# A graph layer with two norms: row counts of the last table store and of the norms' last transfers

### What does this kernel compute?

```python
# x: (6250, 256), src and dst: (106250,) sorted by dst, edge_attr: (106250, 64)
ei = concatenate([x[src], edge_attr], axis=-1)
core = maximum(ei @ W1 + b1, 0.0) @ W2 + b2
gate = sigmoid(ei @ Wg + bg)
agg = segment_sum(gate * core, dst, num_segments=6250)
out = agg + x
out = layernorm(out) * gamma + beta
result = layernorm(x + out)
```

### Which lines change?

The table in DRAM gets 6272 rows instead of 6250, and the store of its last tile moves all 128 rows of the slot; the last 22 rows are never gathered. In the norms the last chunk's three transfers (of x, of the sums, of the output) are each made as two, of 96 and of 10 rows, and the waits count both. What is computed is the same.

```diff
--- before.py
+++ after.py
@@ -58,7 +58,7 @@
 
 def gnn_program(nc, xT, x, src_t, dst_t, dst, eaT, w1, b1, w2, b2, wg, bg, gamma, beta, ident_d, iota_d, out):
     assert NT == XC * XCHUNKS and 0 < NREST <= P and QPG < TAIL < RING
-    node_table = nc.dram_tensor("node_table", (N, 2 * H), F32).ap()
+    node_table = nc.dram_tensor("node_table", (NT * P, 2 * H), F32).ap()
     node_sum = nc.dram_tensor("node_sum", (SUM_ROWS, H), F32).ap()
     with ExitStack() as ctx:
         def sb(name, shape, dt=F32):
@@ -264,6 +264,14 @@
                 return P, NR, slice(first, first + P * NR)
             return NREST, 1, slice(first, N)
 
+        def norm_parts(c):
+
+            first = c * P * NR
+            if c < NCHUNKS:
+                return [(slice(0, P), NR, slice(first, first + P * NR))]
+            whole = NREST // 16 * 16
+            return [(slice(0, whole), 1, slice(first, first + whole)), (slice(whole, NREST), 1, slice(first + whole, N))]
+
         @block.sync
         def _(sp):
 
@@ -315,9 +323,9 @@
                                  xT_v[:, :, (c + 2) * XN:(c + 2) * XN + n]).then_inc(x_loaded[c % 2], 16)
                 if tt == 5 and c + 1 < XCHUNKS:
                     sum_start(c + 1)
-                m = min(P, N - t * P)
+
                 sp.wait_ge(table_biased, t + 1)
-                sp.dma_start(node_table[t * P:t * P + m, :], tab_out[0:m, t % TS, :]).then_inc(table_stored[t % TS], 16)
+                sp.dma_start(node_table[t * P:(t + 1) * P, :], tab_out[:, t % TS, :]).then_inc(table_stored[t % TS], 16)
 
             sp.dma_start(gamma_b[:], gamma[None, :].to_broadcast([P, H])).then_inc(scales_loaded, 16)
             sp.dma_start(beta_b[:], beta[None, :].to_broadcast([P, H])).then_inc(scales_loaded, 16)
@@ -347,21 +355,23 @@
                 load_next(WINS - 1, 1, n=QUADS - (WINS - 1) * QPG)
 
             def load_x(c):
-                rows, R, at = norm_rows(c)
-                sp.dma_start(x_rows(c)[0:rows, 0:R, :], x[at, :].rearrange("(p r) f -> p r f", r=R)).then_inc(n_x_loaded[c], 16)
+                for rows, R, at in norm_parts(c):
+                    sp.dma_start(x_rows(c)[rows, 0:R, :], x[at, :].rearrange("(p r) f -> p r f", r=R)).then_inc(n_x_loaded[c], 16)
 
             def load_sum(c):
-                q, (rows, R, at) = c % NS, norm_rows(c)
+                q = c % NS
                 if c >= NS:
 
                     sp.wait_ge(n_stored[q], 16 * (c // NS))
-                sp.dma_start(n_sum[0:rows, q, 0:R, :], node_sum[at, :].rearrange("(p r) f -> p r f", r=R)).then_inc(n_loaded[q], 16)
+                for rows, R, at in norm_parts(c):
+                    sp.dma_start(n_sum[rows, q, 0:R, :], node_sum[at, :].rearrange("(p r) f -> p r f", r=R)).then_inc(n_loaded[q], 16)
 
             def store(c):
-                q, (rows, R, at) = c % NS, norm_rows(c)
+                q = c % NS
 
                 sp.wait_ge(n_applied, c + 1)
-                sp.dma_start(out[at, :].rearrange("(p r) f -> p r f", r=R), n_sum[0:rows, q, 0:R, :]).then_inc(n_stored[q], 16)
+                for rows, R, at in norm_parts(c):
+                    sp.dma_start(out[at, :].rearrange("(p r) f -> p r f", r=R), n_sum[rows, q, 0:R, :]).then_inc(n_stored[q], 16)
 
 
 
@@ -377,7 +387,7 @@
             sp.wait_ge(pass_open, more + 2)
             skewed([(load_sum, 1), (store, NS)])
             for q in range(NS):
-                sp.wait_ge(n_stored[q], 16 * ((NC + NS - 1 - q) // NS))
+                sp.wait_ge(n_stored[q], 16 * ((NC + NS - 1 - q) // NS + (q == NCHUNKS % NS)))
 
         @block.scalar
         def _(act):
@@ -778,7 +788,7 @@
 
                 rows, R, _ = norm_rows(c)
                 q = c % NS
-                dve.wait_ge(n_loaded[q], 16 * (c // NS + 1))
+                dve.wait_ge(n_loaded[q], 16 * (c // NS + len(norm_parts(c))))
                 for r in range(R):
                     last = nc.vector.bn_stats(n_bn[0:rows, c % 2, r, :], n_sum[0:rows, q, r, :])
                 last.then_inc(n_bn_done, 1)
@@ -848,7 +858,7 @@
 
                 rows, R, _ = norm_rows(c)
                 v = x_rows(c)[0:rows, 0:R, :]
-                dve.wait_ge(n_x_loaded[c], 16)
+                dve.wait_ge(n_x_loaded[c], 16 * len(norm_parts(c)))
                 nc.vector.tensor_tensor(v, v, beta_b[0:rows, None, :].to_broadcast([rows, R, H]), ALU.add).then_inc(n_xb_done, 1)
 
             def beta_ahead(c):
```

### Where does the old version spend its time?

The page is one execution under the profiler, slowest core; times in us unless marked ns, Lnnn a source line. Parts: engine busy times, 40 slices in busy tenths (PEclk is TensorE's granted clock), DMA queues, the critical chain, the costliest instruction groups (busy, mean ns, idle before and its releaser), DMA issues.

```text
span 1507.5 us, 37234 instructions
## 1 busy us (share of the span) xinstructions
PE 1380.0 (92%) x13612; PEld 1319.2 (88%) x13612; DVE 1134.7 (75%) x1649; ACT 1132.1 (75%) x1305; POOL 1050.5 (70%) x912
## 2 busy tenths in 40 slices
PE   6959999999999999999999999999999999999500
PEld 4749999999999999999999999999999999999500
DVE  4537777777777777777777777777777777777797
ACT  2118888888888888888888888888888888888478
POOL 1337777777777777777777777777777777777100
PEclk9979999999999999999999999999999999999855
DMA  8977777777777777777777777777777777778443
GB/s 286 339 229 219 196 196 195 195 195 196 196 195 197 196 195 196 195 196 195 195 196 195 196 196 195 195 195 195 196 195 195 196 196 196 195 196 275 152 155 138
DMA packets 125191, 303.44 MB, mean 201 GB/s; under 512 B 18924, under 2 KB 57286, under 8 KB 125045
## 3 DMA queue, kind: packets, MB, share of 16 engines
q0 software_dynamic: 76640, 227.34, 57.5%
q1 hardware_dynamic: 48229, 75.48, 16.3%
q10 hardware_dynamic: 288, 0.26, 0.1%
HBM read 274.48 MB, written 34.93 MB: 205 GB/s over the span
## 4 chain that ended last, share of the span: by engine, by line
PE 89%; DVE 5%; DMA 3%; ACT 1%; POOL 1%; issue 1%; SPq 0%; ACTq 0%; DVEq 0%; POOLq 0%
PE ps_cb L589 39%; PE ps_sb L603 16%; PE ps_hb L569 12%; PE ps_gb L578 10%; PE ps_hb L554 9%; PE ps_hb L541 4%; DVE n_sum L820 1%; DVE n_sum L807 1%; DMA node_table<-n_sum 1%; DVE n_bn L783 1%; POOL gat L883 1%; DMA x_raw<-in_xT 1%; DMA node_sum<-win_sum,sum_idx 1%; DMA gat<-node_table,src_idx 0%; DVE n_x_late L852 0%
## 5 line engine op out<-in xcount | busy, mean ns | idle before, releaser
L883 POOL DMA_INDIRECT gat<-node_table,src_idx x832 | 906.8, 1090 | 273.8 <-issue 231.9
L589 PE MATMUL ps_cb<-w_hi,h_hi 128*128 128x256 f32 x1664 | 469.2, 282 | 1.4 <-ACT ps_cb L414 1.4
L589 PE MATMUL ps_cb<-w_hi,h_lo 128*128 128x256 f32 x1664 | 468.2, 281 | 0.0
L589 PE MATMUL ps_cb<-w_lo,h_hi 128*128 128x256 f32 x1664 | 468.1, 281 | 0.0
L725 DVE SCALAR_TENSOR_TENSOR h_lo<-ps_hb,h_hi 128x1024 fp32r<-128x1024 f32 x208 | 254.7, 1225 | 180.5 <-ACT h_hi L440 180.5
L414 ACT ACTIVATE ps_cb<-b_b 128x1024 f32<-128x1024 f32 x208 | 214.1, 1029 | 197.7 <-DVE msg L695 197.7
L695 DVE TENSOR_TENSOR msg<-ps_cb,gate 128x1024 f32<-128x1024 f32 x208 | 254.7, 1224 | 101.4 <-PE ps_cb L589 101.4
L589 PEld LDWEIGHTS ps_cb<-w_hi,h_hi 128*128 128x128 f32 x1664 | 313.4, 188 | 1.9 <-ACT ps_cb L414 1.8
L589 PEld LDWEIGHTS ps_cb<-w_lo,h_hi 128*128 128x128 f32 x1664 | 313.5, 188 | 0.0
L589 PEld LDWEIGHTS ps_cb<-w_hi,h_lo 128*128 128x128 f32 x1664 | 313.1, 188 | 0.0
L699 DVE TENSOR_TENSOR m_lo<-msg,m_hi 128x1024 fp32r<-128x1024 f32 x208 | 254.9, 1225 | 23.8 <-ACT m_hi L421 23.5
(11 more groups left out here) (82 smaller groups left out, 1974.8 us busy)
## 6 DMA issues: line engine op xcount, KB each, us to landing
ea_raw<-in_eaT SPq DMA_DIRECT2D x138, 192.0 KB
gat<-node_table,src_idx POOLq DMA_INDIRECT x832
node_table<-n_sum SPq DMA_DIRECT2D x48, 256.0 KB, 6.6
n_sum<-node_sum SPq DMA_DIRECT2D x16, 384.0 KB, 3.7
out<-n_sum SPq DMA_DIRECT2D x16, 384.0 KB, 2.6
x_raw<-in_xT SPq DMA_DIRECT2D x6, 896.0 KB, 9.9
node_sum<-in_x SPq DMA_DIRECT2D x6, 896.0 KB
n_x<-in_x SPq DMA_DIRECT2D x8, 384.0 KB, 9.6
```

Source lines behind the costliest of these rows:

```text
L589: mm = nc.tensor.matmul(ps_c[:, t, :], a[:, p, t // 2, c, (t % 2) * P:(t % 2 + 1) * P], b[:, c, :], start=False, stop=(t % 2 == 1 and n == ...
L883: nc.gpsimd.indirect_dma_start(gat[:, i, t, :], None, node_table, bass.IndirectOffsetOnAxis(ap=src_idx[:, col:col + 1], axis=0)).then_inc( ...
```

### How long did it take before?

| what | before |
|---|---|
| time, median of 3 runs | 1510.84 us (1510.47 to 1515.82) |
| the profiled execution's own time | 1509.43 us |
| its span | 1507.5 us |
| PE busy | 1380.0 us (92%) |
| DVE busy | 1134.7 us (75%) |
| ScalarE busy | 1132.1 us (75%) |
| chain of waits, by engine | PE 89%, DVE 5%, DMA 3% |

### What was expected?

PE was taken to bound the kernel for most of its time, untouched by the change; 3.9 us at the table's end plus 2.3 us at the program's end gave 6.2 us, from 1510.84 to about 1504.6 us, range 1501.5 to 1508.0.

### Faster or slower?

The edit hardly moved the run time (-0.44%).

After the change the kernel takes 1504.16 us (median of 22 runs, 1500.77 to 1512.41), beside 1510.77 us for the kernel before, measured with it (median of 22, 1508.15 to 1516.32). The ratio is 0.9956, with a 95% interval of 0.9945 to 0.9968: 6.6 us less, and by the interval between 5 and 8 us.

What follows compares the result with a forecast made beforehand.

Steps and rivals of the forecast that it cites:

- PE bounds the kernel, and the change does not touch it: Whole kernel: PE bounds it for most of its time; the change acts only at two places where nothing but a DMA is awaited.
- The last table store holds the first gather and has two engines' worth of traffic: End of the table: the 106-row store holds the chain for 7.37 us; two of about three busy engines put down to it.
- With 128 rows it lands in 3.5 us, 3.9 us less: End of the table: the last store, made of 128 rows, expected at about 3.5 us as its queue is emptying, 3.9 us less.
- The gain passes to the end: Main stage: the whole stage starts earlier by the 3.9 us saved at the last table store.
- The sum of 6.2 us: Whole kernel: 3.9 us from the table store plus 2.3 us from the last output store, from 1510.84 to about 1504.6 us.
- The last output store falls from 5 us to 2.7, 2.3 us less: End of the program: 96 rows over all engines and 10 issued about 0.3 us behind take 2.7 us, 2.3 us less.
- The split loads of x and of the sums cost the chain nothing: Last chunk of the norms: splitting loads issued far ahead adds a few tenths to SyncE's waiting queue, nothing to the chain.
- The way to the other side: Main stage: moved node_sum delays gathers a tenth of a microsecond per 208 groups, about 1525 us; slower by over 0.5%: 0.03.

### Why was the prediction right, and which of its terms was off?

The measured time is 6.6 us below that of before. Its main cause is the number of DMA engines on which the two awaited transfers ran, which follows from their row counts. 106 rows ran on two engines, and 96 or 128 rows run on all or nearly all 16. That is shown from both sides: with the last table store alone made of 128 rows the kernel took 1505.27 us beside 1509.92 for the kernel before; with the same 106 rows at the same addresses sent as 96 and 10 it took 1505.58; and with 127 rows, on one engine, it took 1513.96. The DMA share while such a transfer is awaited shows the engines: 0.06 for 127 rows, 0.11 to 0.13 for the 106 rows of the output (and 0.11 from 97 to 98 us for those of the table), and 0.91 while the 96 rows of the table moved with little else. With 128 rows it was 0.56, with other loads in it.

The Trainium skill, page "DMA: Bandwidth & Descriptors", section "Why a DMA increments its semaphore by 16 and not by 1", states that a transfer runs on the largest number of engines up to 16 that divides the sizes of the slowest dimension on both sides, and gives 96 and 128 partitions as 16 engines and 127 as one. By that rule 106 is two and 10 is ten. The traces agree for 127 and for 106, by the shares just given; that 10 rows run on ten engines no trace here isolates.

- **PE bounds the kernel, and the change does not touch it.** Right. From the first gather to the end of PE's last window sum but one it took 1314.38 us before and 1314.45 after, so the earlier start is passed on in full nearly to the end of the main stage.
- **The last table store holds the first gather and has two engines' worth of traffic.** Right. It held the chain for 7.37 us and holds it for 2.02.
- **With 128 rows it lands in 3.5 us, 3.9 us less.** The direction was right, the size too small: 2.02 us, 5.35 less. It was placed between the median of 4.7 us and the best of 2.4 us of the eight full stores before it, though those were issued at a DMA share of 0.85. Behind the last store the share was 0.20, and it beat them all.
- **The gain passes to the end.** Right within what the runs can tell. In the one pair of profiles 0.8 us went between PE's last window sum but one and the norms. PE's last window sum, eight matmuls behind an idle stretch of 2.86 us, ran at a granted clock of 0.50 after the change (0.41 us for a matmul) and at 1.00 before (0.28 us), so the copy by ScalarE that follows ended late and the last addition into DRAM began 0.3 us later. This addition then took 4.46 us in place of 3.93. The other profiles go the same way: at the full clock it took 3.89 us (the norms' part alone) and 4.11 (96 and 10 rows), at the half clock 4.53 (128 rows alone) and 4.52 (127 rows). These are one profile of each kernel; why the clock was low in three of them, and why the addition itself took longer there, stays open, and nothing shows that the change is the cause. The kernel with 127 rows, whose first gather starts late (104.69 us), has the low clock too, so it does not come with the earlier start.
- **The sum of 6.2 us.** It came out close partly by luck. The two changed stretches shrank by 5.34 + 2.38 = 7.7 us in the profiles, 1.5 us more than the forecast, nearly all of it in the term for the table store. The measured 6.6 us (interval 5 to 8) contains both sums. With the table's part alone the time fell by 3.8 us (interval 2 to 5) by the ratio and by 4.65 us by the medians, where its stretch shrank by 5.3 us; so the time confirms the 3.9 us of the forecast while the trace shows that its term for the store was 1.4 us too small.
- **The last output store falls from 5 us to 2.7, 2.3 us less.** Right. From ScalarE's last write to the end of the span it took 5.31 us and takes 2.93, 2.38 less; with the norms' part alone it was 2.9 too, and the time fell by 1.5 us (interval 0 to 3). The prediction put the whole wait down to the 106 rows. The full chunk before them is in flight too: after the change its store is issued at 1495.40 us and lands in 2.6, so at about 1498.0 of 1498.8 us. By this estimate the last rows add under 1 us now, and little is left to win there.
- **The split loads of x and of the sums cost the chain nothing.** Right. From the first load of the sums to ScalarE's last write it took 76.76 us in both profiles.
- **The way to the other side: the longer table moves node_sum, and the gathers land later.** It did not happen, since PE's stretch up to the last window sum but one has the same length (1314.38 and 1314.45 us).

The two parts alone add up to 3.8 + 1.5 = 5.3 us by the ratios and 4.65 + 1.56 = 6.2 us by the medians, beside 6.6 for the whole change, which is within their intervals. The 8.7 us between the two profiled spans is more than the change is worth: 1.87 us of it lies ahead of the changed store, where both kernels do the same work. Of that, 1.51 us is one group of 36 matmuls that began at a granted clock of 0.50 in the profile of the kernel before and at 1.00 in the other. And the profiled execution after was the fastest of its 22.

### What carries over to other kernels?

Look at the last tile of every loop whose transfer something waits for. If its row count has no large divisor up to 16 (for 106 it is 2, for 127 it is 1), expect it to run on few DMA engines. Where nothing else moves, it shows as a DMA share of one or two sixteenths while the chain waits. Pad it to the full tile where the rows behind it may be written, or send it as a multiple of 16 and a small rest. Here each cure took about 5 us off the wait for the table, and the second took 2.4 us off the wait for the output. Where nothing waits for the transfer, as for the loads of x and of the sums here, it gained nothing. And before a difference of a microsecond or two between two profiles is put down to a change, look at the granted clock of each stretch: here it made 1.5 us in a stage that the change does not touch.

### What did the runs show of the hardware that was not expected?

A store on one engine also held up SyncE itself. In the kernel with 127 rows SyncE's next DMA issue, of gamma, took 4.05 us; after the change the same issue took 0.43 us. The two rows are from the timelines of SyncE (start, length, what), of the kernel with 127 rows

```profile
91.30 4.05 SPq L331 DMA_DIRECT2D gamma_b<-in_gamma  x1
```

and of the kernel after:

```profile
91.31 0.43 SPq L330 DMA_DIRECT2D gamma_b<-in_gamma  x1
```

The 106 rows on two engines did not do this: in the kernel before, the issue of gamma behind them took 0.35 us. On the chain it cost nothing here, and no run tells why it happens.

TensorE's clock differed between profiles that do the same work. Behind the same idle stretch of 2.86 us the last window sum ran at a granted clock of 1.00 in three of the six profiles (0.28 us for a matmul) and at 0.50 in the other three (0.41 us), but for its first matmuls. GpSimd's last addition into DRAM, which follows, was on record as busy for 1.61, 1.73 and 1.86 us in the first three and for 2.31 us in each of the others, where it started 0.5 us before ScalarE's table load of 1.28 us had ended. Whether that overlap is what makes it longer, no run shows.
